# Graph network on Trainium2: eight 32-bit places per load in the merge passes, the node tile's place computed in TensorE's registers

## Chip, cores, metric

One core of a Trainium2 chip. The time is the device time of one execution in microseconds (us), less is better. The kernel is one launch, from the inputs in device memory to the output in device memory.

## What is computed

Four graph layers on 50,000 nodes of 128 floats, with 50,000 edges (`src`, `dst`) sorted by target; each layer is added to its input:

```python
edge_index = jnp.stack([src, dst])
h = relu(layernorm(x));  x = x + L0(h, edge_attr, ...)     # principal neighbourhood aggregation
h = relu(layernorm(x));  x = x + L1(h, src, dst, ...)      # attention
h = relu(layernorm(x));  x = x + L2(h, ...)                # GCN
h = relu(layernorm(x));  x = x + L3(edge_index, h)         # three hops of LightGCN

def hop(x):                       # L3: three times, the mean of x and the three results is returned
    return segment_sum(x[src] * norm[:, None], dst, num_segments=50000)
```

The targets are drawn as `50000 * u ** 2` with u uniform, and sorted. So the share x of the edges ends at the share x^2 of the nodes: low nodes have many edges, high ones few.

## The kernel before

Nodes and edges are cut into tiles of 128: 392 edge tiles (`TILES`) and 392 node tiles, four to a group (`TPG`), 98 groups (`GROUPS`). The program runs in stages that follow each other. Up to about 5,100 us it builds tables from the edge list and does L0, L1 and the matrix product of L2. Then come four **merge passes**: p0 sums the messages of the GCN layer, p1, p2 and p3 are the three hops of L3. All four use the class `Merge` (lines 1837 to 1920).

A pass is a walk of 784 steps (`STEPS`) over edge tiles and node tiles, both in ascending order, as in merging two sorted lists. A step adds what one edge tile gives to one node tile: one matmul in float32 (two instructions in the profile for each, and two weight loads) of a 128x128 matrix of zeros and ones ("hot", which edge of the tile goes to which node) with the 128 gathered rows of the edge tile, added up in PSUM. After a step either the edge tile or the node tile moves on by one, so the step's number is always the edge tile's number plus the node tile's. Which of the two moves depends on the edges. It is not known when the program is built, so the addresses of the matmul's operands come out of registers.

The parts of a pass, each on an engine of its own:

- GpSimd, `Merge.gathers` (line 1865): for each edge tile an indirect DMA (line 1876) that fetches 128 rows of 512 bytes into a ring of 32 tiles (`LEAD`) in SBUF. It waits until the ring has room, by a count that it loads into a register (line 1869), and for the landing of the group before (line 1882).
- ScalarE, `Merge.widen` (line 1884): for four steps at a time, loads two 16-bit counts into registers (line 1886), waits for the edge tiles, for the free PSUM bank and for four steps of TensorE, and turns the bytes of the hot matrices into float32 (line 1892, semaphore `hot_there`).
- TensorE, `Merge.sums` (line 1894): for eight steps at a time, one load of the places into registers (line 1899), then eight times: register arithmetic that makes two addresses, and the matmul (line 1907). Every fourth matmul raises `steps`. A register load, register arithmetic and the handing over of matmuls are done in order by TensorE's instruction sequencer. The matmuls themselves queue behind it.
- VectorE: for each group of four node tiles whose steps are done (`Merge.complete`, a register load on line 1916 and a wait), it scales the sums, adds or normalises, and clears or refills the PSUM bank (`free`). There are eight banks (`BANKS`). In p1 and p2 this is lines 2090, 2094 and 2103; in p3 lines 2175, 2159, 2167 and 2183; in p0 line 1980 and what follows it, with the thirteen short operations of `inverse_roots` (line 1998) once in seven groups.
- SyncE moves whole groups of node rows, 256 KB each: per group of node tiles three transfers.

The places are made once, in the stage "mp" (from line 824), by VectorE from the edge list: for step s, `tile_f` is the edge tile's number and `node_f = step_no - tile_f` the node tile's. Both are taken modulo 32 (`LEAD`) and stored as bytes: `step_row` holds for each eight steps eight places of edge tiles and eight of node tiles, 16 bytes.

## Time and profile before

| | |
|---|---|
| median of 3 runs | 7667.85 us (7660.69 to 7672.31) |
| the profiled execution, its own time | 7669.78 us |
| its span in the profile | 7668.1 us |
| busy: TensorE matmul, VectorE, GpSimd, ScalarE | 69%, 62%, 50%, 34% of the span |
| passes p0, p1, p2, p3 begin at (first load of line 1899) | 5099.6, 5757.8, 6410.1, 7060.4 us |
| last matmul of each begins at | 5732.6, 6404.1, 7054.7, 7661.2 us |

The profile is one execution, cut into instructions with start and duration. A busy TensorE is not one at its peak, since its matmuls overlap. "Issue" is time in which an engine's queue of work was empty and no semaphore held it: its sequencer had not yet handed over the next instruction. An engine named with a q ("PEldq") is the sequencer of that engine, whose register loads and register arithmetic are not counted as busy. [...]

### The profile page before, as it was taken

Reading aid. Unit: us, or ns where it says so; the run is one execution under the profiler, and the core shown is the slowest. Engines: PE = TensorE matmul, PEld = TensorE weight load, DVE = VectorE, ACT = ScalarE, POOL = GpSimd, SP = SyncE. Lnnn points to the kernel's source line nnn. Section 1 sums busy time; section 2 is a strip of 40 time slices with the busy share of each in tenths; the row PEclk is TensorE's granted clock in tenths of the full one; section 3 lists DMA queues with packets and bytes.
Section 4 is the critical chain, followed back from the end, with each engine's and each line's share of the span. In section 5 each row is a group of like instructions: output and inputs, shape, how many; then the busy total and the mean of one; then the engine's idle time right before and its main releaser. Section 6 shows DMA issues by size and latency. Waiting matters only on the chain. (4 is left out here: it accounts for less than half of the span.)

```text
span 7668.1 us, 108328 instructions
## 1 busy us (share of the span) xinstructions
PE 5265.4 (69%) x26059; PEld 3945.5 (51%) x26060; DVE 4753.5 (62%) x13559; ACT 2625.5 (34%) x5500; POOL 3855.7 (50%) x3845
## 2 busy tenths in 40 slices
PE   4655887999999997866776777755554554554555
PEld 3434665666666665544554444444544544544455
DVE  6985776666666663338998888844781342243267
ACT  3543555333333334432222555532211211221122
POOL 0004665333333326765554777667627744753773
PEclk8886888999999999988888888875665665666566
DMA  5545666444444434434455666655763664566476
GB/s 162 168 139 116 202 201 196 132 131 134 134 134 134 131 112 121 122 109 130 146 150 156 202 204 203 204 156 155 216 175 103 181 183 120 158 184 168 122 203 197
DMA packets 1206395, 1206.73 MB, mean 157 GB/s; under 512 B 227819, under 2 KB 910596, under 8 KB 1205984
## 3 DMA queue, kind: packets, MB, share of 16 engines
q1 hardware_dynamic: 846624, 493.12, 23.4%
q0 software_dynamic: 144512, 337.01, 17.1%
q10 hardware_dynamic: 215040, 374.17, 13.0%
q8 instruction: 77, 1.26, 0.1%
q14 instruction: 142, 1.16, 0.0%
HBM read 647.14 MB, written 559.12 MB: 157 GB/s over the span
## 5 line engine op out<-in xcount | busy, mean ns | idle before, releaser
L1907 PE MATMUL p_acc<-p_ring,p_hot 128*128 x6272 | 1349.1, 400 | 1209.1 <-issue 765.1
L1907 PEld LDWEIGHTS p_acc<-p_ring,p_hot 128*128 128x128 f32 x6272 | 1233.7, 300 | 1325.2 <-issue 1325.2
L1876 POOL DMA_INDIRECT p_ring<-z_tab,r_src_i x1176 | 1120.6, 953 | 813.5 <-issue 325.6
L1892 ACT CAST p_hot<-m_s 128x512 f32<-128x512 uint8 x784 | 483.8, 618 | 2074.3 <-PE p_acc L1907 1138.6
L1218 PE MATMUL n_py<-r_w_agg,n_aggt 128*128 128x384 f32 x3136 | 1076.5, 486 | 1.1 <-DVE n_x L1273 1.1
L1218 PEld LDWEIGHTS n_py<-r_w_agg,n_aggt 128*128 128x128 f32 x3136 | 566.5, 191 | 312.3 <-ACT n_aggt L1303 1.3
L2090 DVE TENSOR_TENSOR p_z<-p_acc,r_hop_b 128x512 f32<-128x512 f32 x196 | 135.6, 692 | 816.3 <-PE p_acc L1907 813.1
L1162 POOL TENSOR_TENSOR n_xc<-n_x,r_c_post 128x512 f32<-128x512 f32 x98 | 125.2, 1277 | 895.0 <-DVE n_x L1261 895.0
L425 ACT ACTIVATE n_h<-n_x,n_ln_shift,n_ln_scale 128x128 f32<-128x128 f32 x1176 | 484.0, 481 | 225.4 <-DVE n_ln_shift L418 225.4
L447 POOL DMA_INDIRECT e_rows<-m_tab,r_src_i x392 | 370.6, 945 | 356.1 <-DVE e_scaled L1559 235.0
L447 POOL DMA_INDIRECT e_rows<-b_tab,r_src_i x392 | 425.1, 1085 | 247.3 <-issue 136.6
L1364 POOL DMA_INDIRECT dn_tab<-m_dlog,r_first_i x392 | 409.8, 1045 | 178.5 <-issue 121.2
L1876 POOL DMA_INDIRECT p_ring<-t_tab,r_src_i x392 | 374.7, 956 | 211.9 <-issue 124.6
L447 POOL DMA_INDIRECT n_agg<-e_tab,r_last_i x392 | 396.4, 1011 | 140.6 <-issue 127.2
L447 POOL DMA_INDIRECT n_sums<-e_tab,r_last_i x392 | 378.0, 964 | 133.8 <-issue 92.9
L1261 DVE SCALAR_TENSOR_TENSOR n_x<-n_py,r_nsc,n_xc 128x128 f32<-128x128 f32 x392 | 110.3, 344 | 465.3 <-PE n_py L1221 465.3
L1571 DVE TENSOR_TENSOR_SCAN e_run<-r_keep,e_run,e_pt 128x512 f32<-128x512 f32 (+1 forms) x294 | 354.4, 1261 | 0.0
L1303 ACT COPY n_aggt<-n_pq 128x512 f32<-128x512 f32 x392 | 211.0, 587 | 359.4 <-PE n_pq L435 359.4
L435 PE MATMUL n_pt<-r_ident,n_h 128*128 128x128 f32 x1176 | 187.7, 284 | 180.9 <-ACT n_h L425 159.3
L435 PE MATMUL e_pt<-r_ident,e_scaled 128*128 128x128 f32 x1176 | 203.2, 303 | 144.4 <-DVE e_run L1571 125.0
L879 POOL IOTA mp_step_no<- 98x8 f32 x1 | 0.1, 138 | 573.5 <-POOLq L162 573.5
L399 DVE BATCH_NORM_STATS2 n_ln_stats<-n_x 128x6 f32<-128x128 f32 x1176 | 256.3, 281 | 39.2 <-DMA n_x<-in_x 29.8
(311 smaller groups left out, 11219.4 us busy)
## 6 DMA issues: line engine op xcount, KB each, us to landing
e_tab<-e_res ACTq DMA_DIRECT2D x98, 1024.0 KB
e_tab<-e_res ACTq DMA_DIRECT2D x98, 776.0 KB
z_tab<-p_z SPq DMA_DIRECT2D x294, 256.0 KB
h_tab<-n_h ACTq DMA_DIRECT2D x196, 256.0 KB, 3.7
n_h<-h_tab SPq DMA_DIRECT2D x196, 256.0 KB
y_tab<-p_total SPq DMA_DIRECT2D x196, 256.0 KB
p_y<-y_tab SPq DMA_DIRECT2D x196, 256.0 KB
n_x<-in_x SPq DMA_DIRECT2D x194, 256.0 KB
```

The lines of the kernel that those rows point to most:

```text
L399: ins = v.bn_stats(self.stats[:, u, k, :], self.src(u)[:, k, :])
L425: ins = act.activation(self.dst(u)[:, k, :], self.src(u)[:, k, :], ACT.Relu, scale=self.scale[:, u, k:k + 1], bias=self.shift[:, u, k:k + 1])
L435: ins = pe.transpose(dst[:, k * P:(k + 1) * P], src[:, k, :], ident[:, :])
L447: pool.indirect_dma_start(out=dst[:, k, :], out_offset=None, in_=table[:, :], in_offset=bass.IndirectOffsetOnAxis(ap=index[:, t:t + 1], ax ...
L1218: pe.matmul(py[k][:, :], aggt[:, q, k * P:(k + 1) * P], w_agg[:, q, :, :].rearrange("p j n -> p (j n)"), start=(q == 0), stop=False, skip_ ...
L1303: act.copy(aggt[:, q, :], pq[q % 2][:, :]).then_inc(q_taken, 1)
L1364: pool.indirect_dma_start(out=dn_tab[:, :], in_=dlog[:, u, k, :], in_offset=None, out_offset=bass.IndirectOffsetOnAxis(ap=first_i[:, t:t + ...
L1571: v.tensor_tensor_scan(t[:, u, :], m[0:n], p[:, :], t[:, 1 - u, ROWS - 1:ROWS], ALU.mult, ALU.add).then_inc(scanned[j], 1)
L1876: pool.indirect_dma_start(out=self.ring[:, slot * D:(slot + 1) * D], out_offset=None, in_=self.table[:, :], in_offset=bass.IndirectOffsetO ...
L1892: act.copy(self.hot[:, t % TPG, :], s8[:, t, :]).then_inc(self.hot_there, 1)
L1907: ins = pe.matmul(acc[:, bass.ds(at[IPG * TPG + s], 1), :].rearrange("p o d -> p (o d)"), self.hot[:, t % TPG, k * P:(k + 1) * P], ring[:, ...
L2090: v.tensor_tensor(z[:, u], merge.bank_rows(g), cols(hop_b, g), ALU.mult).then_inc(z_there, 1)
```

## The change

Before, one load brings 16 bytes into 16 registers, for eight steps. Now one load brings eight 32-bit words into 8 registers: the places of the edge tiles alone. The node tile's place is computed: step number minus tile number, modulo 32, written as `(place * 31 + step % 32) % 32`, where 31 stands for minus one and `step % 32` is a constant of the unrolled program. The addresses are formed by slices of the flat buffers. In the stage "mp" the steps of VectorE that made the node places, the clamp's copy and the bytes go. A step after the last edge tile (its hot matrix is zero) now names the ring's place 8, that of tile 392, and not that of tile 391.

```diff
--- before.py
+++ after.py
@@ -339,7 +339,7 @@
         dpad_tab = dram("dpad_tab", (TILES + 1, P), I32)
         ends_tab = dram("ends_tab", (2, TILES))
         cnt_tab = dram("cnt_tab", (NPAD,))
-        step_tab = dram("step_tab", (GROUPS, IPG * 2 * TPG), U8)
+        step_tab = dram("step_tab", (GROUPS, IPG * TPG), I32)
         need_tab = dram("need_tab", (GROUPS, IPG * 2), U16)
         ring_tab = dram("ring_tab", (GROUPS, 1), U16)
         node_tab = dram("node_tab", (GROUPS, 1), U16)
@@ -352,7 +352,7 @@
         eps = R.sb("eps", [P, 1])
         src_i = R.sb("src_i", [P, TILES], I32)
         gcn_b, dinv_b, hop_b, quarter_b = (R.sb(n, [P, TILES]) for n in ("gcn_b", "dinv_b", "hop_b", "quarter_b"))
-        step_row = R.sb("step_row", [1, GROUPS, 2, IPG * TPG], U8)
+        step_row = R.sb("step_row", [1, GROUPS, IPG * TPG], I32)
         need_row = R.sb("need_row", [1, ITERS, 2], U16)
         ring_row = R.sb("ring_row", [1, GROUPS], U16)
         node_row = R.sb("node_row", [1, GROUPS], U16)
@@ -838,10 +838,9 @@
             below_n = S.sb("below_n", [GROUPS, TILES])
             tile_f, tile_c, node_f, base_f = (S.sb(n, [GROUPS, 2, TPG]) for n in ("tile_f", "tile_c", "node_f", "base_f"))
             ring_f, node_sum = S.sb("ring_f", [GROUPS, 1]), S.sb("node_sum", [GROUPS, 1])
-            tile_i, clamp_i, node_i = (S.sb(n, [GROUPS, 2, TPG], I32) for n in ("tile_i", "clamp_i", "node_i"))
+            tile_i = S.sb("tile_i", [GROUPS, 2, TPG], I32)
             need_i = S.sb("need_i", [GROUPS, 2, 2], I32)
-            place_i = S.sb("place_i", [GROUPS, 2, 2, TPG], I32)
-            place_8 = S.sb("place_8", [GROUPS, 2, 2, TPG], U8)
+            place_i = S.sb("place_i", [GROUPS, 2, TPG], I32)
             count_i = S.sb("count_i", [GROUPS, 2, 2], I32)
             count_16 = S.sb("count_16", [GROUPS, 2, 2], U16)
             ring_16, node_16 = S.sb("ring_16", [GROUPS, 1], U16), S.sb("node_16", [GROUPS, 1], U16)
@@ -861,12 +860,12 @@
                     sp.dma_start(ring_end[:, :], ends_tab[1].rearrange("(g k) -> g k", k=TPG)).then_inc(loaded, 16)
                     sp.dma_start(cnt_t[:, :, :], cnt_tab.rearrange("(g k p) -> g k p", p=P, k=TPG)).then_inc(loaded, 16)
                     sp.wait_ge(tabled, 1)
-                    sp.dma_start(step_tab, place_8[:, :, :, :].rearrange("g w h c -> g (w h c)")).then_inc(stored, 16)
+                    sp.dma_start(step_tab, place_i[:, :, :].rearrange("g h c -> g (h c)")).then_inc(stored, 16)
                     sp.dma_start(need_tab, count_16[:, :, :].rearrange("g h w -> g (h w)")).then_inc(stored, 16)
                     sp.dma_start(ring_tab, ring_16[:, :]).then_inc(stored, 16)
                     sp.dma_start(node_tab, node_16[:, :]).then_inc(stored, 16)
                     sp.wait_ge(stored, 64)
-                    sp.dma_start(step_row[:, :, :, :].rearrange("o g w c -> o (g w c)"),
+                    sp.dma_start(step_row[:, :, :].rearrange("o g c -> o (g c)"),
                                  step_tab.rearrange("g c -> (g c)").unsqueeze(0)).then_inc(stored, 16)
                     sp.dma_start(need_row[:, :, :].rearrange("o t w -> o (t w)"),
                                  need_tab.rearrange("g c -> (g c)").unsqueeze(0)).then_inc(stored, 16)
@@ -900,14 +899,10 @@
                     link(v.tensor_tensor(node_f[:, :, :], step_no[:, :, :], tile_f[:, :, :], ALU.subtract))
                     link(v.tensor_copy(tile_i[:, :, :], tile_f[:, :, :]))
                     link(v.tensor_scalar(tile_c[:, :, :], tile_f[:, :, :], float(TILES - 1), None, ALU.min))
-                    v.tensor_copy(clamp_i[:, :, :], tile_c[:, :, :])
-                    v.tensor_copy(node_i[:, :, :], node_f[:, :, :])
                     v.tensor_scalar(need_i[:, :, 0], tile_c[:, :, TPG - 1], float(TPG), None, ALU.add)
                     link(v.tensor_scalar(need_i[:, :, 1], node_f[:, :, TPG - 1], float(TPG), None, ALU.add))
-                    v.tensor_scalar(place_i[:, 0], clamp_i[:, :, :], LEAD - 1, None, ALU.bitwise_and)
-                    v.tensor_scalar(place_i[:, 1], node_i[:, :, :], LEAD - 1, None, ALU.bitwise_and)
+                    v.tensor_scalar(place_i[:, :, :], tile_i[:, :, :], LEAD - 1, None, ALU.bitwise_and)
                     link(v.tensor_scalar(count_i[:, :, :], need_i[:, :, :], 2, None, ALU.logical_shift_right))
-                    v.tensor_copy(place_8[:, :, :, :], place_i[:, :, :, :])
                     v.tensor_copy(count_16[:, :, :], count_i[:, :, :])
                     link(v.tensor_scalar(ring_f[:, :], ring_end[:, TPG - 1:TPG], 1.0, None, ALU.add))
                     link(v.tensor_copy(ring_16[:, :], ring_f[:, :]))
@@ -1893,20 +1888,19 @@
 
             def sums(self, pe):
 
-                ring = self.ring[:, :].rearrange("p (i d) -> p i d", d=D)
-                acc = self.acc[:, :].rearrange("p (j d) -> p j d", d=D)
                 for w in range(GROUPS):
                     _, at = nc.values_load_multi_w_load_instructions(
-                        step_row[0:1, w, :, :].rearrange("o a c -> o (a c)"), engines=[mybir.EngineType.PE], min_val=0,
+                        step_row[0:1, w, :], engines=[mybir.EngineType.PE], min_val=0,
                         max_val=LEAD - 1, skip_runtime_bounds_check_because=KEPT)
                     for s in range(IPG * TPG):
                         k = s % TPG
                         t = w * IPG + s // TPG
                         if k == 0:
                             pe.wait_ge(self.hot_there, t + 1)
-                        ins = pe.matmul(acc[:, bass.ds(at[IPG * TPG + s], 1), :].rearrange("p o d -> p (o d)"),
+                        node = (at[s] * (LEAD - 1) + (w * IPG * TPG + s) % LEAD) % LEAD
+                        ins = pe.matmul(self.acc[:, bass.ds(node * D, D)],
                                         self.hot[:, t % TPG, k * P:(k + 1) * P],
-                                        ring[:, bass.ds(at[s], 1), :].rearrange("p o d -> p (o d)"),
+                                        self.ring[:, bass.ds(at[s] * D, D)],
                                         start=False, stop=False, skip_group_check=True)
                         if k == TPG - 1:
                             ins.then_inc(self.steps, TPG)
```

Where TensorE walks over eight steps (the fourth merge pass, any of its loads), its program reads before the change (ISA is the instruction that holds up to six register operations, MATMUL the step):

```order
L1907 ISA
L1907 MATMUL p_acc<-p_ring,p_hot 128x128
L1899 TENSOR_LOAD r_step_row
L1907 ISA
L1907 MATMUL p_acc<-p_ring,p_hot 128x128
L1907 ISA
```

and now, where the lines have moved:

```order
L1901 ISA x2
L1901 MATMUL p_acc<-p_ring,p_hot 128x128
L1892 TENSOR_LOAD r_step_row
L1901 ISA x2
L1901 MATMUL p_acc<-p_ring,p_hot 128x128
L1901 ISA x2
```

The load stays one instruction with half as many registers, and each step has two instructions of register arithmetic ahead of its matmul, where it had one. The first holds six operations as before (the ring's address, and of the node tile's place a multiplication, an addition and the modulo), the second three more (two multiplications and an addition).

In the stage "mp", VectorE makes the tables. Before:

```order
L901 CAST mp_tile_i<-mp_tile_f 98x8
L902 TENSOR_SCALAR mp_tile_c<-mp_tile_f 98x8
L903 CAST mp_clamp_i<-mp_tile_c 98x8
L904 CAST mp_node_i<-mp_node_f 98x8
L905 TENSOR_SCALAR mp_need_i<-mp_tile_c 98x2
L906 TENSOR_SCALAR mp_need_i<-mp_node_f 98x2
L907 TENSOR_SCALAR mp_place_i<-mp_clamp_i 98x8
L908 TENSOR_SCALAR mp_place_i<-mp_node_i 98x8
L909 TENSOR_SCALAR mp_count_i<-mp_need_i 98x4
L910 CAST mp_place<-mp_place_i 98x16
L911 CAST mp_count<-mp_count_i 98x4
```

Now:

```order
L900 CAST mp_tile_i<-mp_tile_f 98x8
L901 TENSOR_SCALAR mp_tile_c<-mp_tile_f 98x8
L902 TENSOR_SCALAR mp_need_i<-mp_tile_c 98x2
L903 TENSOR_SCALAR mp_need_i<-mp_node_f 98x2
L904 TENSOR_SCALAR mp_place_i<-mp_tile_i 98x8
L905 TENSOR_SCALAR mp_count_i<-mp_need_i 98x4
L906 CAST mp_count<-mp_count_i 98x4
```

Four small operations are gone, and one (`mp_place_i`) works on the unclamped tile numbers.

## Rows read from the trace of the kernel before

**Rows 1.** Line 1907, whole span: count, ns least/median/most, first and last start

```profile
L1907 PE MATMUL p_acc<-p_ring,p_hot x6272: 274/421/578, 5111.2 to 7661.2; 128*128 x196
L1907 PEldq FUSED_REGOPS  x3136: 74/74/94, 5111.0 to 7660.3; - x196
  issue: 2090.3, 722
```

**Rows 2.** The load of the places, line 1899, in the passes p0, p1 and p3

```profile
L1899 PEldq TENSOR_LOAD <-r_step_row x98: 3784/4328/6879, 5099.6 to 5724.4; - x98
L1899 PEldq TENSOR_LOAD <-r_step_row x98: 3784/4838/5942, 5757.8 to 6396.1; - x98
L1899 PEldq TENSOR_LOAD <-r_step_row x98: 3784/4264/4601, 7060.4 to 7654.8; - x98
```

**Rows 3.** The matmuls of line 1907 in the passes p0 and p1

```profile
L1907 PE MATMUL p_acc<-p_ring,p_hot x1568: 274/421/578, 5111.2 to 5732.6; 128*128 x196
L1907 PE MATMUL p_acc<-p_ring,p_hot x1568: 274/421/578, 5765.7 to 6404.1; 128*128 x196
```

**Rows 4.** TensorE in order of time, p1: start, length, xcount, idle before

```profile
6106.32 3.78 PE L1907 MATMUL p_acc<-p_ring,p_hot 128*128 x16 [5.11 <-issue]
...
6155.76 3.68 PE L1907 MATMUL p_acc<-p_ring,p_hot 128*128 x16 [2.84 <-issue]
```

**Rows 5.** The same view in pass p0 and in pass p3

```profile
5444.09 2.05 PE L1907 MATMUL p_acc<-p_ring,p_hot 128*128 x16 [1.67 <-issue]
...
5473.71 3.39 PE L1907 MATMUL p_acc<-p_ring,p_hot 128*128 x16 [2.10 <-issue]
...
7441.42 2.70 PE L1907 MATMUL p_acc<-p_ring,p_hot 128*128 x16 [1.94 <-issue]
...
7474.88 3.77 PE L1907 MATMUL p_acc<-p_ring,p_hot 128*128 x16 [2.68 <-issue]
```

**Rows 6.** GpSimd's gathers in order of time, pass p1

```profile
6001.80 0.94 POOL L1876 DMA_INDIRECT p_ring<-z_tab,r_src_i  x1 [0.30 <-issue]
6003.05 0.94 POOL L1876 DMA_INDIRECT p_ring<-z_tab,r_src_i  x1 [0.30 <-issue]
```

**Rows 7.** VectorE in order of time, one group in p1

```profile
6009.33 0.69 DVE L2090 TENSOR_TENSOR p_z<-p_acc,r_hop_b 128x512 f32<-128x512 f32 x1 [4.70 <-PE p_acc L1907]
...
6011.30 0.48 DVE L2103 MEMSET p_acc<- 128x512 f32 x1 [0.25 <-DVE p_total L2094]
```

**Rows 8.** The same view, p0 (one group to the next) and p3

```profile
5560.87 0.69 DVE L1980 TENSOR_TENSOR p_x<-p_acc,r_gcn_b 128x512 f32<-128x512 f32 x1 [0.87 <-PE p_acc L1907]
...
5564.49 0.66 DVE L1980 TENSOR_TENSOR p_x<-p_acc,r_gcn_b 128x512 f32<-128x512 f32 x1
...
7404.77 1.12 DVE L2175 SCALAR_TENSOR_TENSOR p_res<-p_acc,r_quarter_b,p_part 128x128 f32<-128x128 f32 x4 [2.56 <-PE p_acc L1907]
...
7407.74 0.48 DVE L2183 MEMSET p_acc<- 128x512 f32 x1
```

**Rows 9.** A short VectorE operation of p0, one line of thirteen

```profile
L2012 DVE TENSOR_TENSOR p_square<-p_square,p_minus_half x42: 186/188/261, 5245.9 to 5739.9; 128x28 f32<-128x28 f32 x42
```

**Rows 10.** DMA in pass p1: bytes in all, and the gathers' queue

```profile
DMA packets 165988, 102.34 MB, mean 158 GB/s; under 512 B 10912, under 2 KB 159679, under 8 KB 165951
q0 software_dynamic: 12544, 25.72, 15.7%
```

**Rows 11.** 10 us of p1: busy by engine, clock, DMA share, GB/s

```profile
6080.00:6090.00 10.00, 5.53 (x24) 5.25 (x25) 4.44 (x13) 1.24 (x2) 7.56 (x9) 0.50 0.92 253
```

**Rows 12.** Loads of one 16-bit value (GpSimd) and of two (ScalarE)

```profile
L1869 POOLq TENSOR_LOAD <-r_ring_row x360: 269/276/930, 5137.5 to 7592.5; - x180
L1886 ACTq TENSOR_LOAD <-r_need_row x784: 465/472/1511, 5105.2 to 7650.4; - x196
```

**Rows 13.** Register arithmetic: three operations on TensorE, three comparisons on GpSimd

```profile
L1207 PEldq FUSED_REGOPS  x46: 51/51/62, 1369.3 to 2791.0; - x46
L243 POOLq FUSED_REGOPS  x1: 191/191/191, 15.8 to 15.8; - x1
```

## Prediction

> **What bounds the kernel now.** I read the busy shares first: no engine is full, so the end is set by who waits for whom. The view of line 1907 [rows 1] then shows where to look: TensorE sat idle 2090.3 us before the merge matmuls with the cause "issue", that is, no semaphore held them and the sequencer had not handed them over. The sequencer's own rows tell why. One load of 16 places takes 3.78 us at least, 4.33 us at the median in p0, 4.84 in p1, 4.26 in p3 [rows 2]; 392 of them, about 1770 us, are most of that idle time.
>
> In order of time, p1 walks from 6106.32 to 6155.76 in eight rounds of eight steps (the rows between are of the same kind), 6.18 us each, and idle "issue" stands before them [rows 4]. p0 needs (5473.71 - 5444.09)/5 = 5.92 us for a round, p3 (7474.88 - 7441.42)/6 = 5.58 [rows 5]. A round's matmuls take 3.78 us at most. So a round is the sequencer's: load 4.84 plus 1.34 us for eight steps, 0.17 us a step, of which 0.074 is the register arithmetic [rows 1].
>
> That is not the whole pass. A gather costs GpSimd 1.25 us, start to start [rows 6], so 392 take 489 us, less than the pass (p1: 5757.8 to 6404.1, 646 us [rows 2, 3]). Early in a pass almost every step needs a new edge tile, and gathers bind; later most steps are new node tiles, and the sequencer binds. The targets are 50000u^2, sorted: at the share x of the edges, 392(x + x^2) steps are done. A pass must then take at least
>
> 489x + c(784 - 392x - 392x^2) for every x, with c the time of a step.
>
> The worst x is (1.247/c - 1)/2. With c = 6.18/8 it is 0.31 and gives 634 us for p1 (measured 646); with p3's 5.58, 589 (measured 601, from 7060.4 [rows 2] to 7661.2 [rows 1]); with p0's 5.92, 614.5 (measured 633 [rows 2, 3]). The rest of 12 (p0: 19) us is filling and draining, which I leave as it is. The formula fits three different rounds, so I use it for the change.
>
> **The change, part by part.**
>
> *The load.* 392 loads bring 8 words instead of 16 bytes. No row shows a load of several 32-bit words. Nearest rows: one 16-bit value 0.276 us, two 0.472 [rows 12], sixteen 8-bit values 3.78. So narrow values are paid one by one at 0.20 to 0.24 us, whether of one or of two bytes, and bytes are not what is paid. Lower bound: one access, 0.28 us. Upper bound: eight values one by one with today's disturbance, half of 4.84, 2.42 us. [...] The exact value hardly matters, see below.
>
> *The arithmetic.* Each step gets a second instruction. Three operations cost 0.051 us on TensorE [rows 13], handing over one more instruction 0.05 to 0.10 (0.17 - 0.074 is what two cost now); I take 0.06. In the first instruction a modulo takes the place of a plain operation. No row shows one: bounds are 0 and 0.055 us more, the latter from three comparisons at 191 ns, the only other non-plain operations [rows 13]; I take 0.02. Together +0.13 us, 0.30 a step (0.27 to 0.37).
>
> *The round* becomes 0.9 + 8 x 0.30 = 3.3 us of the sequencer instead of 6.18. The matmuls, 3.78 at most, are then later than it. With 3.78 the formula gives 495 us. It gives 509 with 4.2, so any load up to 1.8 us keeps TensorE out of the way of what comes next.
>
> *What is late next.* (a) Gathers alone, 489 us. (b) VectorE: with k us for a group of node tiles the pass takes 489x + 98k(1 - x^2), at worst 98k + 610/k. p1, p2: 2.45 us from the first operation to the end of the clearing [rows 7] and 0.3 for its register load, 491 us. p3: 3.45 [rows 8], 515. p0: 3.62 [rows 8] plus 13 short operations of 0.19 in seven groups [rows 9], 3.97, 543. (c) DMA: the pass moves 25.7 MB of gathers and 76.6 MB in step with the nodes [rows 10]; in a stretch of 92% DMA share it moved 253 GB/s [rows 11], so full is 275. 489x + (25.7(1 - x) + 76.6(1 - x^2))/0.275 is 512 us at worst. p0 also loads 12.8 MB of hot bytes, 528.
>
> *Sum.* The largest limit, and 5 us a pass because limits that lie close take turns: p1 and p2 634 - 512 - 5 = 117 each, p3 589 - 515 - 5 = 69, p0 614.5 - 543 - 5 = 67. Together 370 us. Stage "mp" loses four tiny VectorE operations and moves 1.6 KB more: nothing, since the table's trip is a few DMAs whose fixed time stays. 7669.8 - 370 = 7300 against the profiled execution, which lies 2 us above the median of the runs: 7298.
>
> [...] The loads in p1 cost 4.84 us for 16 values, 0.30 each [rows 2]. [...]
>
> **Rivals.**
>
> 1. *Values are paid one by one whatever their width.* For it: the three widths and counts that the trace has all fit 0.20 to 0.24 us each. Against: all of them are narrower than a register. The load is then 2.42 us in p1 and 2.13 in p3 (half of 4.26), the rounds 4.82 and 4.53: 540 and 524 us by the formula, p0 stays VectorE's 543. Gains 2 x 89 + 60 + 67 = 305: 7363 us. [...]
>
> 2. *DMA is full sooner.* Gathers and node rows of one pass share the queues; if they sustain 240 GB/s and not 275 (p1's mean is 158 [rows 10]), the passes take 540 us (p0: 564). Gains 2 x 89 + 44 + 46 = 268: 7400 us. For it: short rows of 512 bytes, and the late part of a pass would ask for over 300 GB/s. Against: 253 was reached with share left.
>
> 3. *The register arithmetic takes the load's place* (slower). All of it is on the sequencer, ahead of each of the 3136 matmuls, so each 0.1 us more per step is 0.8 us in a round. If the modulo is worked out by a long division, it decides from 0.38 us each: then the step is 0.66 and the round 0.9 + 5.3 = 6.2, as now. At 0.45 us the round is 6.74 (680 us in p1, 671 in p3 and p0): 2 x 45 + 82 + 57 = 229 slower, 7897 us. Against: three comparisons with all around them cost 0.191, six plain operations 0.074.
>
> 4. *Nothing moves*, because GpSimd paces the pass. Against: its 489 us against 646, and "issue" before the matmuls deep into the pass. That the change does not do what it says (the compiler splitting the load again) is excluded by the order of the program: one load, two arithmetic instructions a step.
>
> **How the numbers follow.** Forecast 0.62, rival 1 0.21, rival 2 0.12, rival 3 0.03, rival 4 0.02. A measurement of this kernel tells 0.2% (15 us) from no change. Faster: 0.62 + 0.21 + 0.12 = 0.95; same 0.02; slower 0.03. Range: at the fast end no DMA limit and no turns (491, 491, 515, 543 us): 286 + 74 + 72 = 432 less, 7236; at the slow end rival 1 with the dearest arithmetic, rounds of 5.38, 5.09 and 5.13 us, 187 less, 7481. Both ends take everything at its worst; I cut to 7240 and 7430, which holds the forecast and rivals 1 and 2.
>
> **What would show it.** Right: the load's median at or below 1.8 us in all passes; "issue" before line 1901's matmuls down from 2090 to some hundred us; two arithmetic instructions a step, the first 0.07 to 0.13 us; GpSimd's gathers of p1 stretched less than now, over 500 to 520 us; p1 and p2 near 525 us, p3 and p0 near 530 and 566; DMA share near 0.9 late in p1. Wrong: a load near 2.4 us (rival 1); DMA share at 1.0 with under 250 GB/s (rival 2); a step over 0.4 us (rival 3). The forecast falls altogether if a pass stays above 600 us.

## The result, and the profile after

| | before | changed | ratio |
|---|---|---|---|
| median | 7669.94 us (7660.69 to 7672.31, 4 runs) | 7283.57 us (7281.06 to 7286.2, 4 runs) | 0.9498 [0.9482, 0.9515] |
| the profiled execution | 7669.78 us | 7284.73 us | |

386 us less, where 370 were forecast (7298, range 7240 to 7430). The profiled executions differ by 385.1 us. By passes, each from its first register load to that of the next pass, the last to the end of the span:

| | p0 | p1 | p2 | p3 |
|---|---|---|---|---|
| whole pass, before | 658.2 | 652.3 | 650.3 | 607.7 |
| whole pass, changed | 597.7 | 520.1 | 521.2 | 539.7 |
| gain (forecast) | 60.5 (67) | 132.2 (117) | 129.1 (117) | 68.0 (69) |
| to the last matmul, before | 633.0 | 646.3 | 644.6 | 600.8 |
| to the last matmul, changed | 551.8 | 504.0 | 506.2 | 515.7 |
| behind it, before to changed | 25.2 to 45.9 | 6.0 to 16.1 | 5.7 to 15.0 | 6.9 to 24.0 |

The passes gave 389.8 us. The stages ahead of them took 4.7 us longer, a drift: nothing in stage "mp" accounts for it.

The new load, line 1892 in the changed kernel, over p0, p1 and p3 (count, ns least/median/most, first and last start), which answers to [rows 2]:

```profile
L1892 PEldq TENSOR_LOAD <-r_step_row x98: 587/705/1544, 5104.3 to 5652.4; - x98
L1892 PEldq TENSOR_LOAD <-r_step_row x98: 587/882/1798, 5702.0 to 6202.5; - x98
L1892 PEldq TENSOR_LOAD <-r_step_row x98: 587/592/1402, 6743.3 to 7255.5; - x98
```

Eight words cost 0.587 us at least, against 3.784 for sixteen bytes. The steps, now line 1901, in the same form as [rows 1]:

```profile
L1901 PEldq FUSED_REGOPS  x6272: 37/78/148, 5115.5 to 7258.7; - x196
L1901 PE MATMUL p_acc<-p_ring,p_hot x6272: 273/420/578, 5115.8 to 7259.0; 128*128 x196
  issue: 1067.5, 633
  ACT p_hot L1887: 794.3, 330
```

There are two instructions of register arithmetic a step. Read one by one, the first takes 101 ns at the median, the second 51, and from one step's first instruction to the next step's it is 0.288 us, where it was 0.153 before. Now the groups of the page, the busy time and mean ns of one, then the idle time ahead with what ended most of it:

```profile
L1901 PE MATMUL p_acc<-p_ring,p_hot 128*128 x6272 | 1278.2, 375 | 873.2 <-ACT p_hot L1887 794.3
L1901 PEld LDWEIGHTS p_acc<-p_ring,p_hot 128*128 128x128 f32 x6272 | 1150.8, 263 | 1001.3 <-issue 991.0
L1871 POOL DMA_INDIRECT p_ring<-z_tab,r_src_i x1176 | 1124.9, 957 | 518.1 <-issue 336.9
L1887 ACT CAST p_hot<-m_s 128x512 f32<-128x512 uint8 x784 | 481.3, 618 | 1676.4 <-POOLq L1877 1459.9
```

and of the kernel before, the same groups:

```profile
L1907 PE MATMUL p_acc<-p_ring,p_hot 128*128 x6272 | 1349.1, 400 | 1209.1 <-issue 765.1
L1907 PEld LDWEIGHTS p_acc<-p_ring,p_hot 128*128 128x128 f32 x6272 | 1233.7, 300 | 1325.2 <-issue 1325.2
L1892 ACT CAST p_hot<-m_s 128x512 f32<-128x512 uint8 x784 | 483.8, 618 | 2074.3 <-PE p_acc L1907 1138.6
```

Two things are to be seen. First, "issue" in [rows 1] is the sum of two queues of TensorE: 765.1 us ahead of matmuls and 1325.2 ahead of weight loads. Now it is 1067.5, of which the weight loads have 991.0, so the matmuls 77. Between two matmuls that wait for a hot matrix, the weight load's queue also runs empty, and the profile puts that down to "issue". The row that tells how long TensorE lacks work is the matmul's own. Second, the casts of ScalarE waited for TensorE before. Now they wait for GpSimd's line 1877, the one that says that an edge tile has landed. In p1 (waits, us in total, times, longest):

```profile
ACT p_hot L1887 <- POOLq L1877: 397.3, 96, 54.8
DVE p_z L2084 <- PE p_acc L1901: 246.2, 57, 55.5
PE p_acc L1901 <- ACT p_hot L1887: 211.2, 77, 53.4
DVE p_total L2088 <- DMA p_y<-x_tab: 23.8, 34, 1.8
```

So the chain is now gather, landing, cast, matmul. The gathers run back to back through the whole pass, 0.94 us and 0.30 between two:

```profile
L1871 POOL DMA_INDIRECT p_ring<-z_tab,r_src_i x392: 940/944/953, 5702.5 to 6195.2; - x196
```

492.7 us from first to last start, where 392 x 1.25 us by [rows 6] make 489; before it was 581.0 (5758.4 to 6339.4). Late in p1 TensorE walks like this (start, length, what, count, idle before), against [rows 4]:

```profile
6142.67 2.74 PE L1901 MATMUL p_acc<-p_ring,p_hot 128*128 x16 [0.18 <-issue]
6146.29 2.73 PE L1901 MATMUL p_acc<-p_ring,p_hot 128*128 x16 [0.88 <-issue]
6150.12 2.56 PE L1901 MATMUL p_acc<-p_ring,p_hot 128*128 x16 [1.11 <-issue]
6153.85 2.52 PE L1901 MATMUL p_acc<-p_ring,p_hot 128*128 x16 [1.16 <-issue]
6157.35 2.54 PE L1901 MATMUL p_acc<-p_ring,p_hot 128*128 x16 [0.97 <-issue]
6160.93 2.53 PE L1901 MATMUL p_acc<-p_ring,p_hot 128*128 x16 [1.05 <-issue]
```

A round takes (6160.93 - 6142.67)/5 = 3.65 us instead of 6.18, and sixteen matmul instructions about 2.5 instead of up to 3.78. The loads of the same rounds:

```profile
L1892 PEldq TENSOR_LOAD <-r_step_row x6: 895/1142/1247, 6141.4 to 6159.4; - x6
```

Here a load takes 1.14 us at the median, more than the 0.88 of the whole pass, and the load's period of (6159.4 - 6141.4)/5 = 3.60 leaves 2.46 us for eight steps and what lies between. So late in p1 the rounds are still paced by TensorE's sequencer, but the last gather starts only at 6195.2 us, 11 us before the last matmul, and leaves it little to win. Stretches of the pass (start and end, length, busy by engine, granted clock, DMA share, GB/s), first p1 late, then the latter part of p3:

```profile
5960.00:6215.00 255.00, 175.94 (x968) 158.97 (x968) 158.31 (x427) 74.43 (x121) 175.52 (x186) 0.85 0.95 270
6930.00:7265.00 335.00, 233.04 (x1192) 210.59 (x1192) 265.12 (x808) 90.50 (x148) 243.83 (x246) 0.78 0.87 240
```

and the kernel before, in p1:

```profile
5960.00:6390.00 430.00, 237.96 (x1110) 219.90 (x1110) 174.85 (x476) 86.53 (x140) 217.27 (x231) 0.63 0.66 182
```

The DMA queues are 95% busy at 270 GB/s in the late part of p1 (share 1.04, so full, at 297 GB/s from 6100 to 6205 us), and VectorE is busy for 265 of 335 us in p3. Those are the next limits, together with GpSimd.

### The profile page after: what moved, and what is told of

Same layout as the page of the kernel before. It is cut to its first block and busy times, and to the rows that moved or that the text cites. A ratio compares the mean times of both kernels' runs of the same rounds, so it can differ in the third digit from the quotient of the medians.

```text
span 7283.0 us, 111461 instructions
## 1 busy us (share of the span) xinstructions
PE 5200.7 (71%) x26060; PEld 3869.0 (53%) x26060; DVE 4755.8 (65%) x13555; ACT 2623.2 (36%) x5500; POOL 3863.6 (53%) x3845
## 5 line engine op out<-in xcount | busy, mean ns | idle before, releaser
L1901 PE MATMUL p_acc<-p_ring,p_hot 128*128 x6272 | 1278.2, 375 | 873.2 <-ACT p_hot L1887 794.3
L1901 PEld LDWEIGHTS p_acc<-p_ring,p_hot 128*128 128x128 f32 x6272 | 1150.8, 263 | 1001.3 <-issue 991.0
L447 POOL DMA_INDIRECT n_agg<-e_tab,r_last_i x392 | 396.8, 1012 | 140.9 <-issue 129.1
```

Of the source, the lines that this page charges most:

```text
L447: pool.indirect_dma_start(out=dst[:, k, :], out_offset=None, in_=table[:, :], in_offset=bass.IndirectOffsetOnAxis(ap=index[:, t:t + 1], ax ...
L1901: ins = pe.matmul(self.acc[:, bass.ds(node * D, D)], self.hot[:, t % TPG, k * P:(k + 1) * P], self.ring[:, bass.ds(at[s] * D, D)], start=F ...
```

## The experiments

Each is made from the changed kernel or from the one before, as said. "Passes" are the whole passes in us, as in the table above, for p0/p1/p2/p3. Passes of the changed kernel: 597.7/520.1/521.2/539.7.

### Which part gives the gain: the width alone

From the kernel before: sixteen places stay, as 32-bit words. No place is computed.

```diff
-        step_tab = dram("step_tab", (GROUPS, IPG * 2 * TPG), U8)
+        step_tab = dram("step_tab", (GROUPS, IPG * 2 * TPG), I32)
...
-        step_row = R.sb("step_row", [1, GROUPS, 2, IPG * TPG], U8)
+        step_row = R.sb("step_row", [1, GROUPS, 2, IPG * TPG], I32)
...
-                    v.tensor_copy(place_8[:, :, :, :], place_i[:, :, :, :])
```

> The kernel before with its 16 places a round kept as 32-bit words, no place computed. Theory A (the width of the values is the lever: whole words come a few at a time): the load falls from 4.84 us (median in p1) to about 1.2 us, a round of the sequencer to 1.2 + 0.3 + 1.3 = 2.8 us, under the 3.1 us of the changed kernel, and the time is the changed kernel's, 7284 us within 15. Rival B (the lever is how many values a load brings; 16 words still cost twice eight and the extra disturbances with them): load near 2 us or more and 7300 to 7350 us. Rival C (values are paid one by one at 0.24 us whatever their width): 7670 us.

Measured: 7293.96 us (7290.11 to 7297.66), ratio 0.9501 [0.9484, 0.9518]; passes 603.4/523.1/522.2/537.5. The load of sixteen words and the arithmetic:

```profile
L1897 PEldq TENSOR_LOAD <-r_step_row x392: 1101/1242/2765, 5109.8 to 7267.0; - x196
L1905 PEldq FUSED_REGOPS  x3136: 74/74/94, 5120.5 to 7270.7; - x196
```

The ratio is that of the changed kernel (0.9498), within the intervals. The wider values alone do what the whole change does. Computing the node's place takes 0.51 us more off the load (1.101 to 0.587 us) and adds about 1.1 us of arithmetic to a round (eight steps of 0.288 instead of 0.153 us). By then neither decides, since gathers, VectorE and DMA pace the passes.

### The change without the wider values

From the changed kernel: the eight places as bytes, `step_tab` and `step_row` U8 and one `tensor_copy` to bytes.

> The changed kernel with its eight places kept as bytes. Theory A (width): eight bytes cost 8 x 0.234 = 1.9 us at least, about 2.3 at the median in p1; the round is 2.3 + 2.4 = 4.7 us, by the formula 535 us for p1 where the limits of the changed kernel lie near 502; p1 and p2 each 33 us longer, p3 about 8, p0 none: about 7358 us. Rival B (number of values): the load is 0.6 us as with words and the time 7284 us.

Measured: 7406.3 us (7400.38 to 7428.67), ratio 0.9647 [0.9629, 0.9664]; passes 606.8/572.3/576.1/555.4.

```profile
L1894 PEldq TENSOR_LOAD <-r_step_row x392: 1917/2336/4457, 5116.4 to 7415.8; - x196
```

1.917 for eight bytes and 3.784 for sixteen: 0.24 us each, (3.784 - 1.917)/8 = 0.233 for each further one. So bytes are paid one by one, and words are not: (1.101 - 0.587)/8 = 0.064 for each further word. The time missed its expectation by 48 us; the load thrice, below, shows the same.

Against the kernel before, this is the half of the change that is not the width: eight bytes in place of sixteen, and the node's place computed. It makes the kernel 3.5% faster by itself, where the width alone gives 5.0% and both together 5.0%. The two halves do not add up, because either brings TensorE's rounds near the next limits.

### The arithmetic alone

From the kernel before: the sixteen bytes are loaded as they were, and the node's place is computed as in the change (the tiles' places come from the unclamped numbers, as there).

```diff
-                        ins = pe.matmul(acc[:, bass.ds(at[IPG * TPG + s], 1), :].rearrange("p o d -> p (o d)"),
+                        node = (at[s] * (LEAD - 1) + (w * IPG * TPG + s) % LEAD) % LEAD
+                        ins = pe.matmul(self.acc[:, bass.ds(node * D, D)],
...
-                                        ring[:, bass.ds(at[s], 1), :].rearrange("p o d -> p (o d)"),
+                                        self.ring[:, bass.ds(at[s] * D, D)],
```

> The kernel before (16 bytes a load) with the node tile's place computed as in the change. Theory: the arithmetic stands in the sequencer's chain, 0.289 us a step where it was 0.153, so the p1 round grows from 6.18 to about 7.2 us, by the formula 718 us instead of 634; p3 670 instead of 589, p0 676 instead of 614: 311 us slower, about 7980 us. Rival: the arithmetic hides behind the matmuls that are queued, and the time stays at 7670 us.

Measured: 7989.43 us, ratio 1.0404 [1.0384, 1.0424]; passes 725.4/732.2/733.5/690.6. Late in p1:

```profile
6302.98 3.46 PE L1906 MATMUL p_acc<-p_ring,p_hot 128*128 x16 [3.07 <-issue]
...
6324.24 3.60 PE L1906 MATMUL p_acc<-p_ring,p_hot 128*128 x16 [3.43 <-issue]
```

Three rounds in 21.26 us, 7.09 each. Less a load of 4.79, the median in p1, that is 0.288 us a step, where it was 0.17 at the forecast's reading. Where the sequencer is the bound, the computed place is dear: without a shorter load to pay for it, it makes this kernel 4% slower.

### How much of the load is free

From the changed kernel: the same eight words loaded three times, and all three used.

```diff
+                    ats = [nc.values_load_multi_w_load_instructions(
...
+                        max_val=LEAD - 1, skip_runtime_bounds_check_because=KEPT)[1] for _ in range(3)]
+                    at = [ats[s % 3][s] for s in range(IPG * TPG)]
```

> The changed kernel with the row of eight words loaded three times a round (each step's place from one of the three), so loads of 1.8 us at least, about 2.2 with disturbances. Theory (loads up to about 1.8 us are free, since gathers, VectorE and DMA set the passes): the round is 2.2 + 2.4 = 4.6 us, by the formula 530 us against 502 in p1 and p2, 8 more in p3, none in p0: 7284 + 60 = about 7344 us, of 460 us of added loading. Rival (the sequencer still sets every round): 2 x 392 x 0.59 = 460 us slower, 7745 us. Rival (loads wholly off the path): 7284 us.

Measured: 7400.31 us (7379.76 to 7405.36), ratio 0.9632 [0.9611, 0.9654]; passes 606.5/565.6/563.8/553.2. Late in p1:

```profile
6181.86 3.44 PE L1902 MATMUL p_acc<-p_ring,p_hot 128*128 x16 [2.11 <-issue]
...
6202.88 3.67 PE L1902 MATMUL p_acc<-p_ring,p_hot 128*128 x16 [3.25 <-issue]
```

A round is (6202.88 - 6181.86)/4 = 5.26 us. Three loads of 0.75 (the mean in p1) and eight steps of 0.288 make only 4.55. The difference lies in both parts: the twelve loads of this stretch take 0.89 us in the mean, longer than those of the whole pass, and the eight steps with what lies between them 2.6 us instead of 2.3. From 6100 to 6270 us a round takes 4.97 us in the mean. The forecast's formula gives 549 us for that, and 561 with the 12 us of filling and draining that it found before; TensorE's last matmul came after 559.8. So the formula held, and the round that I put into it was too short. The same goes for the changed kernel: 0.86 (mean load in p1) + 2.31 = 3.17, measured 3.65, which gives 492 + 12 = 504 us, and 504.0 was measured to the last matmul.

### A second modulo

From the changed kernel:

```diff
-                        node = (at[s] * (LEAD - 1) + (w * IPG * TPG + s) % LEAD) % LEAD
+                        node = (at[s] * (LEAD - 1) + (w * IPG * TPG + s) % LEAD) % (2 * LEAD) % LEAD
```

> The changed kernel with a second modulo in each step (modulo 64, then modulo 32; the same place). Theory: a modulo costs about 0.04 us (the instruction of five plain operations and one modulo takes 101 ns, that of six plain ones 74), so a step goes from 0.289 to about 0.33 us, a round from 3.2 to 3.5 us, still under what gathers and VectorE ask: the time stays at 7284 us within 15. Rival (the sequencer sets the rounds even now): 3136 x 0.04 = 125 us slower, 7409 us.

Measured: 7300.57 us (7281.76 to 7318.21), ratio 0.9501 [0.9477, 0.9524]; passes 600.3/521.6/520.2/539.8. Nothing, as against 0.9498, though a step now takes 0.328 us instead of 0.288: register arithmetic is not what sets the changed kernel's time.

### What binds now: DMA

From the changed kernel, in p1 and p2: the running sum of the layers is loaded for the first two groups only. What is left out is the reading of the other 96 groups of that sum, 25 MB a pass.

```diff
-                            landed(v, y_in, u, r)
+                            landed(v, y_in, u, 0)
...
-                            freed(sp, total_there, g)
-                            sp.dma_start(y[:, u], edge_rows_of(sum_in, g)).then_inc(y_in[u], 16)
+                            if g < 2:
+                                sp.dma_start(y[:, u], edge_rows_of(sum_in, g)).then_inc(y_in[u], 16)
```

> The changed kernel, where p1 and p2 load the running sum for the first two groups only and use these two over again: 96 transfers of 256 KB, a quarter of each pass's bytes, are left out; VectorE's work is the same. Theory D (DMA is full late in p1 and p2 and sets them, at 275 to 284 GB/s): by the formula the limit falls from 507 to 491 us (VectorE, gathers), p1 and p2 each 13 us shorter, 7258 us. Theory G (gathers back to back set p1 and p2, as they took 493 of the 489 us they need; DMA share 0.95 costs nothing): p1 and p2 within 5 us, 7275 to 7284 us.

Measured: 7267.41 us, ratio 0.9452 [0.9434, 0.9469]; passes 597.0/505.9/506.1/541.6, so 14 and 15 us less in the two passes that were touched. To the last matmul p1 takes 499.5 us, 4.5 less than in the changed kernel. That is what the gathers gave, which take 488.1 us here and 492.7 there:

```profile
L1871 POOL DMA_INDIRECT p_ring<-z_tab,r_src_i x392: 940/944/954, 5700.8 to 6189.0; - x196
```

The rest, 10 us, is behind the last matmul: the tail is 6.4 us again instead of 16.1. So theory D met the size of the gain but not its place. Up to the last matmul p1 hangs on the gathers, as theory G has it; with the 25 MB more in the queues these take 1% longer, and the end of the pass takes 10 us more.

### What binds now: VectorE in p3

From the changed kernel: the centring of p3 as one operation of 128x512 in place of four of 128x128, with the mean and scale of the first tile of each group. What is left out is the right mean and scale for the other three.

```diff
-                        for k in range(TPG):
-                            ins = v.tensor_scalar(h3[:, u, k, :], x3[:, u, k, :], mv[:, g * TPG + k, 0:1],
-                                                  col(rstd4, g, k), ALU.subtract, ALU.mult)
+                        ins = v.tensor_scalar(h3[:, u], x3[:, u], mv[:, g * TPG, 0:1],
+                                              col(rstd4, g, 0), ALU.subtract, ALU.mult)
```

> The changed kernel, where p3 centres a group of node tiles with one operation of VectorE instead of four (the moments of the first tile are used for all four): 3.45 us a group become about 2.8. Theory V (VectorE sets p3, at 515 us by the formula, where gathers need 489 and DMA about 507): p3 falls by 8 to 20 us, 7264 to 7276 us. Rival (DMA or gathers set p3): within 4 us of 7284.

Measured: 7294.68 us, ratio 0.9478 [0.9456, 0.95]; passes 597.6/522.8/526.8/529.5. The operation takes

```profile
7151.44 0.53 DVE L2152 TENSOR_SCALAR p_h<-p_x,m_mv,p_rstd 128x512 f32<-128x512 f32 x1
```

where four took

```profile
7149.80 1.11 DVE L2153 TENSOR_SCALAR p_h<-p_x,m_mv,p_rstd 128x128 f32<-128x128 f32 x4
```

0.58 us less per group, 57 us of VectorE's work in the pass, and p3 is 10 us shorter. The interval of the whole time does not tell this from no change (p1 and p2 came out 3 and 6 us longer). The pass's own time does: it was 537.5 to 541.6 us in the five kernels that leave VectorE its work and TensorE one load of words a round (the changed one, sixteen words, the second modulo, no running sum, the row moved by four words). Most of the gain, 7.7 us, is behind the last matmul (16.3 us instead of 24.0); the walk to it took 513.3 us, and 512.9 to 517.6 in those five. In the kernel with two loads, below, TensorE comes to its last matmul of p3 8 us later, and p3 is only 1 us longer. So VectorE decides when p3 ends; that it sets TensorE's walk before that is not shown.

### What binds now: the gathers

From the changed kernel: three gathers for each group of four edge tiles after the first eight groups, 302 instead of 392 a pass. What is left out is a quarter of the edge rows: their tiles hold old rows.

```diff
-                    for k in range(TPG if g < GROUPS else 0):
+                    for k in range(0 if g >= GROUPS else TPG if g < RING else TPG - 1):
...
-                        pool.wait_ge(self.got[(g - 1) % RING], 16 * TPG * ((g - 1) // RING + 1))
+                        pool.wait_ge(self.got[(g - 1) % RING], 16 * (TPG + (TPG - 1) * ((g - 1) // RING)))
```

> The changed kernel with three instead of four gathers in every group after the first eight (90 of 392 left out in each pass; the skipped tiles use old rows). Gathers need 377 us instead of 489. Theory G+V (gathers first, then VectorE late in the pass): by the formula with 377x, p1 and p2 401 to 405 us instead of 502, p3 443 instead of 515, p0 480 instead of 543: 2 x 98 + 72 + 63 = 331 us less, 6953 us. Theory D (DMA full at 284 GB/s late in a pass): p1 and p2 427 instead of 502, p3 443, p0 480: 285 us less, 6999 us. Rival (gathers do not bind): 7284 us.

Measured: 7038.51 us (7028.9 to 7042.38), ratio 0.9148 [0.9131, 0.9165]; passes 552.4/447.8/449.1/474.9, 254 us less in all. No other edit made the changed kernel's passes shorter by a sixth of that. That it is GpSimd's work and not the bytes of the gathers follows from the running sum above: 25 MB less a pass gave 4.5 us up to the last matmul, and the 90 gathers here are 6 MB. They are also 112 us of GpSimd a pass, of which the passes give back 45/72/72/65, so other limits come up. In p1 the last matmul begins after 428.4 us, at 6097.3, and before it the queues are full:

```profile
5850.00:6095.00 245.00, 182.15 (x1071) 164.42 (x1070) 166.07 (x444) 83.25 (x135) 151.82 (x161) 0.93 0.99 281
```

That fits theory D in p1 and p2 (75 us each expected, 72 measured). In p0 it missed by 18 us and in p3 by 7, so neither sum, 285 or 331, was met.

### What a load costs: where it begins

The first of these takes the row of words of the changed kernel and moves it by one word in its buffer.

```diff
-        step_row = R.sb("step_row", [1, GROUPS, IPG * TPG], I32)
+        step_row = R.sb("step_row", [1, 1 + GROUPS * IPG * TPG], I32)
...
-                        step_row[0:1, w, :], engines=[mybir.EngineType.PE], min_val=0,
+                        step_row[0:1, 1 + w * IPG * TPG:1 + (w + 1) * IPG * TPG], engines=[mybir.EngineType.PE], min_val=0,
```

> The changed kernel with the row of eight words laid one word later in SBUF, so that no load begins on a boundary of 16 bytes. Theory P (a load fetches up to four words of one 16-byte piece at a time: 0.587 us for two pieces, 1.101 for four): eight shifted words lie in three pieces, the least load becomes about 0.84 us. Rival L (a start of 0.07 us and 0.064 us for each word, wherever it lies): 0.587 us as before. The time stays within 15 us of the changed kernel's in both.

The second makes two loads for eight steps, five words and three:

```diff
+                    at = []
+                    for lo, hi in ((0, 5), (5, IPG * TPG)):
+                        at += nc.values_load_multi_w_load_instructions(
+                            step_row[0:1, w, lo:hi], engines=[mybir.EngineType.PE], min_val=0,
...
```

> The changed kernel with the row loaded in two loads, words 0 to 4 and words 5 to 7. Theory P (pieces of 16 bytes): the five words lie in two pieces, 0.55 to 0.59 us at least; the three in one piece, 0.28 to 0.33 us. Rival L (0.07 us and 0.064 us for each word): 0.39 and 0.26 us. The time stays within 20 us of the changed kernel's in both.

The last two move the row by two and by four words, with 2 and 4 in place of the 1 above.

> The row of words is shifted by two words (8 bytes) instead of one. Every theory goes by an access of about 0.26 us, as the rows so far show it: 0.234 to 0.26 us for one narrow value, 0.587 us for eight words, 1.101 for sixteen, 0.577 for the first five words and 0.77 for three words behind them, 1.93 for eight words shifted by one. Theory Q (an access brings four words when the load begins on a 16-byte boundary, and otherwise one): the load is 1.93 us again and the time 7430 us (7415 to 7445). Theory R (an access brings what is aligned to its own size, so two words from an 8-byte boundary): four accesses, 1.1 us, and with rounds some 0.5 us longer than in the change the time is 7290 to 7310. Theory S (only the address inside the first 4 bytes of a larger block matters, any even shift is free): 0.587 us and 7284.

> The row of words is shifted by four words (16 bytes), so that every load begins on a 16-byte boundary and never on a 32-byte one. Theory Q (16 bytes are the boundary): the load stays at 0.587 us and the time within 15 us of the changed kernel's 7284. Rival (the boundary is 32 bytes, the size of the whole load, or the row must begin where its buffer begins): the load is 1.93 us and the time about 7430.

Measured: moved by one word 7431.56 us (7421.89 to 7441.23), ratio 0.9687 [0.9654, 0.9721]; by two 7416.68 and by four 7296.89 (one run each, the kernel before 7650.63 beside them); in two loads 7329.31 us, ratio 0.9554 [0.9526, 0.9582]. The loads, moved by one word, by two and by four:

```profile
L1892 PEldq TENSOR_LOAD <-r_step_row x392: 1929/2378/4306, 5126.7 to 7428.3; - x196
```

```profile
L1892 PEldq TENSOR_LOAD <-r_step_row x392: 1929/2385/4517, 5099.1 to 7403.4; - x196
```

```profile
L1892 PEldq TENSOR_LOAD <-r_step_row x392: 587/640/1995, 5107.9 to 7267.5; - x196
```

A load of eight words that begins 4 or 8 bytes off costs 1.929 us, as much as eight bytes; one that begins 16 bytes off costs 0.587 again. (Bytes are counted from the beginning of the row's buffer; its own address stands in no trace.) So theory Q holds, and its rivals fall: two words at a time from an 8-byte boundary, any even shift free, and a boundary of 32 bytes. My expectation for the move by one word fell too, under either of its theories, in the load and in the time, which is 148 us above the changed kernel's. In the two loads, five words took 0.577 us at least and the three behind them 0.766: the five as much as the eight together, the three as much as three values one by one. Both theories had the three words at 0.33 us at most, and the time missed its 20 us as well, at 46.

```profile
L1894 PEldq TENSOR_LOAD <-r_step_row x784: 577/768/2351, 5112.6 to 7307.7; - x196
```

One reading fits all of these durations, and is an estimate from them: four words at an access for a load that begins on a 16-byte boundary, one value at an access for any other and for bytes, and about 0.25 us an access (8 words: 2 accesses, 0.587; 16: 4, 1.101; 5: 4 + 1, 0.577; 3 off the boundary: 3, 0.766). What is shown is that the place where the load of eight words begins decides between 0.587 and 1.929 us, and that 16 bytes off is as good as none; a move by 12 bytes was not tried. No trace shows an access.

The two loads also show what was free. They bring 1.77 us of loading to each round (two means of 0.886 in p1) where the change has 0.86. The passes are 601.7/536.2/536.4/540.6: 16 and 15 us more in p1 and p2, 4 and 1 in the others. Late in p1 a round takes 4.44 us ((6187.26 - 6160.63)/6). By the formula, with 12 for filling, that is 532 us; 529.4 were measured to the last matmul:

```profile
6160.63 2.56 PE L1903 MATMUL p_acc<-p_ring,p_hot 128*128 x16 [2.06 <-issue]
...
6187.26 2.54 PE L1903 MATMUL p_acc<-p_ring,p_hot 128*128 x16 [1.69 <-issue]
```

## Why the prediction held, and where it missed

*What bound the kernel before.* Right: TensorE's sequencer, by its load. Reading "issue" as 2090.3 us was loose: 765.1 of it were the matmul queue's, 1325.2 the weight loads', which overlap it. The sum of the forecast did not use that figure, but one of its tests did ("down to some hundred"): 1067.5 by the same row, 77 for the matmuls alone. The test missed by its own words. One of the eight rounds of [rows 4] waited for a hot matrix and not for "issue", which leaves the 6.18 us as they are.

*The load.* The round of the forecast has 0.9 us for it, my estimate, which no run shows; the runs showed 0.587 at least, and means of 0.86 in p1 and 0.70 to 0.80 in the others. That bytes are paid one by one was borne out, 0.233 us for each further one (1.917 for eight, 3.784 for sixteen); values of two bytes stand in the rows of GpSimd and ScalarE alone (0.276 for one, 0.472 for two), and no run loads them on TensorE. Each further word cost 0.064 (0.587 for eight, 1.101 for sixteen). But width alone does not decide: words off the 16-byte boundary cost 1.929/8 = 0.24 us each, as bytes do. The forecast lacked that boundary, on which part of the gain hangs (0.9687 with the row moved by one word, 0.9498 without). Rival 1, values one by one whatever the width, is excluded: it had 2.42 us for the load in p1.

*The arithmetic.* Taken +0.13 us, 0.30 a step. Measured 0.288 where 0.153 had been, +0.135. The first instruction takes 101 ns where six plain operations took 74, so the modulo in it costs 27 ns more than a plain operation; 20 were taken. Rival 3 is excluded, and the edit that has the arithmetic without the shorter load, 1.0404, shows what it would have meant.

*"Any load up to 1.8 us keeps TensorE out of the way."* This step failed. Loads of 1.77 us in all cost 16 us in p1, and loads of 2.25 cost 45. Two terms of it were off. A round late in p1, where it counts, is longer than mean load and steps: there the loads are longer (1.14 us in the rounds shown, against 0.86), and eight steps take 2.46 us and not 2.3. And the limit behind which TensorE was to hide, 512 us, lay lower: at 492, the gathers' own time. By the formula a round of 3.65 us reaches that, so as an estimate from these rows a load is free up to 3.65 - 2.46 = 1.2 us, and not 1.8.

*DMA full at 275 GB/s, 512 us for a pass.* As the largest limit of p1 and p2 this failed. Late in p1 DMA moved 270 GB/s at a share of 0.95, by which full is 270/0.95 = 284, an estimate; with it the same expression gives 507 us, and with 12 for filling 519. TensorE reached its last matmul in 504.0 us: 492.7 for the gathers and 11.3 for filling and draining, and 499.5 with a quarter of the bytes left out, 488.1 and 11.4. So the gathers set the walk, and DMA its end, by a longer tail. This is why p1 and p2 gained 132 and 129 and not 117. How part of the stores comes to lie behind the last matmul is argued from the tails alone. Rival 2, full at 240 GB/s, is excluded: from 6100 to 6205 us DMA moved 297.

*Matmuls of a round 3.78 us at most.* An upper bound that fell away: about 2.5 us at the granted clock of 0.85 late in p1, where it had been 0.63.

*Filling and draining "left as it is".* Failed in size. TensorE came to its last matmul 447 us sooner over the four passes, against 370 forecast, but what lies behind it grew by 57 us (25.2 to 45.9 in p0, 6.9 to 24.0 in p3). TensorE now runs ahead of VectorE and of the stores, and the pass ends with their backlog: the edit that left out DMA bytes took the tail of p1 from 16.1 to 6.4 us, the one that left out VectorE's work that of p3 from 24.0 to 16.3. The two misses nearly cancel: 390 against 370. That is luck. With the tails as they were, the same walks would have given 7669.8 - 447 = 7223 us, below the range. In p0 the backlog is largest, so p0 gained 60.5 and not 67. The walks to the last matmul came to 504, 506, 516 and 552 us, where "near 525, 530 and 566" stood.

*Gathers.* The pass is as long as they are, plus filling and tail: 492.7 us in p1 where 500 to 520 were expected. GpSimd stood in the forecast as the lowest of the next limits, 489 us. In p1 and p2 it is the one that binds first, and a quarter less of it gave 254 us over the four passes, more than any other edit. In p0 the last gather starts 51 us before the last matmul, so something else sets that pass; VectorE, as forecast, is argued, since no run touched its work there.

*Stage "mp" at nothing.* No gain is to be seen there. From the issue of the places' store to the issue of their load back is 15.6 us before (608.26 to 623.89) and 16.2 in the changed kernel (605.32 to 621.52), with twice the bytes. The passes begin at 5104.3 us instead of 5099.6, and in the other runs from 5098 to 5128.

*Still open.* Loads are longer than their least time in part of the cases, 1.798 us at most in p1. In p1 those that overlap in time with a DMA issue of SyncE take 0.98 us in the mean, the others 0.72, and among the others are loads of up to 1.2 us. Leaving out the running sum takes a third of these issues away in p1, and there the median load from 6100 us on fell from 1.07 to 0.86 us. That speaks for the issues, but the bytes went with them, so the cause is not shown.

## What to carry to other kernels

Keep values that TensorE's sequencer loads into registers as 32-bit words, and let each load begin on a 16-byte boundary, as counted from the beginning of their buffer: sixteen of them cost 1.10 us and sixteen bytes 3.78, and eight words moved by one word cost 1.93, as much as eight bytes. Try the width before trading a load for register arithmetic: with words, halving the number of values by arithmetic added nothing here; with bytes the trade is worth 3.5%; and the arithmetic without the shorter load costs 4%. When limits lie within 5% of each other, as here 492, 507 and 515 us, count the work that is left behind the last instruction of the engine that becomes faster, since part of the gain goes there, here 57 of 447 us.

## What the runs showed of the hardware

- A register load on TensorE took, at least, 0.587 us for eight words on a 16-byte boundary of their buffer, 1.101 for sixteen, 1.917 for eight bytes, 3.784 for sixteen bytes, 1.929 for eight words that begin 4 or 8 bytes off such a boundary.
- TensorE's sequencer did register loads and register arithmetic one after the other: in the merge passes of both kernels no two of them overlap, and 0.135 us more of arithmetic a step took a round late in p1 from 6.18 to 7.09 us. In the kernel before, 2251 of the 3136 steps had their matmul start after the arithmetic of the next step had begun.
- A fused register instruction of TensorE took 51 ns with three plain operations, 74 with six, 101 with a modulo among the six.
- The granted clock late in p1 was 0.63 before (317 of 430 us at a granted share of 0.5, the rest at 1.0) and 0.85 in the changed kernel (78 of 255 us at 0.5). Before, TensorE stood idle for 2.8 and 5.1 us ahead of the rounds of [rows 4]; now for about 1. Sixteen matmul instructions took up to 3.78 us before and about 2.5 now. No edit was made to the matmuls.
- GpSimd issued 392 gathers in 492.7 us of p1, 1.26 us each, through a DMA share of 0.95, and in 488.1 us, 1.25 each, with a quarter of the bytes left out, 1% less.
